# Spreading routing coefficients with matmuls 128 rows deep instead of 48

**Trace summary.** The page is one execution under the profiler, slowest core; times in us unless marked ns, Lnnn a source line. Parts: engine busy times, 40 slices in busy tenths (PEclk is TensorE's granted clock), DMA queues, the critical chain, the costliest instruction groups (busy, mean ns, idle before and its releaser), DMA issues.

```text
span 1268.2 us, 16191 instructions
## 1 busy us (share of the span) xinstructions
PE 1182.9 (93%) x5418; PEld 886.1 (70%) x5418; DVE 872.7 (69%) x1352; ACT 717.4 (57%) x892; POOL 285.9 (23%) x181
## 2 busy tenths in 40 slices
PE   2899999999999999999999999999997899789857
PEld 2677777777777777777777777777776566567635
DVE  6676766666777666667676666676766677757588
ACT  3455556566555565665555656655565444444664
POOL 5422221332111111221111112211111000355324
PEclk9899999999999999999999999999998999879976
DMA  5000000000000000000000000000000000000001
GB/s 163 19 19 19 3 9 0 0 0 0 0 0 0 0 0 0 0 0 0 0 0 0 0 0 0 0 0 1 1 1 1 1 1 1 1 1 1 1 0 34
DMA packets 9109, 8.73 MB, mean 7 GB/s; under 512 B 3026, under 2 KB 7828, under 8 KB 8980
## 3 DMA queue, kind: packets, MB, share of 16 engines
q1 hardware_dynamic: 4756, 6.40, 1.6%
q10 hardware_dynamic: 4320, 1.90, 0.6%
HBM read 7.25 MB, written 1.05 MB: 7 GB/s over the span
## 4 chain that ended last, share of the span: by engine, by line
PE 82%; DVE 10%; ACT 3%; issue 3%; DMA 1%; POOL 1%; ACTq 0%; DVEq 0%; POOLq 0%
PE ps L1090 21%; PE ps L1092 20%; PE ps L1091 20%; PE ps L1123 9%; PE ps L1361 3%; PE ps L1245 2%; PE ps L1376 2%; PE ps L1097 2%; DVE max_part L841 2%; PE ps L1130 1%; DMA x_tok<-in_x_dram 1%; DVE act_lo L973 1%; DVE hidden_sq_sum L1059 1%; PE ps L1299 1%; DVE x_centred L800 1%
## 5 line engine op out<-in xcount | busy, mean ns | idle before, releaser
L539 ACT ACTIVATE p_hi<-ps 128x1024 fp32r<-128x1024 f32 x256 | 263.1, 1028 | 348.7 <-PE ps L1092 348.7
L841 DVE TENSOR_REDUCE max_part<-ps 128x1 f32<-128x512 f32 x512 | 336.7, 684 | 82.0 <-PE ps L1123 81.6
L417 POOL TENSOR_TENSOR p_lo<-p_full,p_hi 128x1024 fp32r<-128x1024 f32 x64 | 152.1, 2400 | 715.5 <-ACT p_full L545 715.5
L545 ACT ACTIVATE p_full<-ps 128x1024 f32<-128x1024 f32 x256 | 260.9, 1019 | 0.0
L850 DVE TENSOR_TENSOR p_lo<-p_full,p_hi 128x1024 fp32r<-128x1024 f32 x192 | 241.4, 1257 | 27.3 <-ACT p_full L545 27.2
L1123 PE MATMUL ps<-ctxT_hi,q_hi 96*128 96x512 f32 x512 | 204.7, 410 | 6.5 <-DVE max_part L841 5.4
L1090 PE MATMUL ps<-p_hi,ctx_hi 128*97 128x512 f32 x512 | 205.4, 401 | 1.7 <-POOL p_lo L417 1.1
L1090 PE MATMUL ps<-q_hi,ctxT_hi 97*128 97x512 f32 x512 | 206.1, 403 | 0.5 <-ACT p_full L545 0.5
L1092 PE MATMUL ps<-q_hi,ctxT_lo 97*128 97x512 f32 x512 | 202.6, 396 | 0.0
L1092 PE MATMUL ps<-p_hi,ctx_lo 128*97 128x512 f32 x512 | 202.4, 395 | 0.0
L1091 PE MATMUL ps<-q_lo,ctxT_hi 97*128 97x512 f32 x512 | 202.0, 395 | 0.0
(11 more groups left out here) (239 smaller groups left out, 1345.4 us busy)
## 6 DMA issues: line engine op xcount, KB each, us to landing
weight_stage<-in_w_dram SPq DMA_DIRECT2D x3, 576.0 KB, 3.7
x_tok<-in_x_dram ACTq DMA_DIRECT2D x4, 256.0 KB, 12.1
out_dram<-x_tok SPq DMA_DIRECT2D x4, 256.0 KB, 2.3
ctxT<-in_ctxT_dram SPq DMA_DIRECT2D x1, 768.0 KB, 8.7
ctx_k<-in_ctx_dram ACTq DMA_DIRECT2D x1, 768.0 KB, 11.3
wq0T<-in_wq_dram SPq DMA_DIRECT2D x1, 512.0 KB, 3.6
wo<-in_wo_dram SPq DMA_DIRECT2D x1, 512.0 KB, 10.1
wk0T<-in_wk_dram SPq DMA_DIRECT2D x1, 384.0 KB, 4.9
```

Source lines behind the costliest of these rows:

```text
L417: pool.tensor_tensor(p_lo[:, j % 4, :], p_f[:, j % 2, :], f32(p_hi[:, j % 4, :]), ALU.subtract).then_inc(pl_pool_done, 1)
L539: nc.scalar.activation(p_hi[:, j % 4, :], src, ACT.Exp, scale=SCORE0).then_inc(ph_done, 1)
L545: nc.scalar.activation(p_f[:, j % 2, :], src, ACT.Exp, scale=SCORE0).then_inc(pf_done, 1)
L841: nc.vector.reduce_max(mx_part[:, k // NC, k % NC:k % NC + 1], ps[:, max_bank(k, first), :], axis=AX).then_inc(mx_read, 1)
```

**Starting point.**

| what | value |
|---|---|
| time, median of 3 (lowest to highest) | 1269.48 us (1269.29 to 1274.58) |
| span of the profiled execution | 1268.2 us |
| TensorE (PE) matmul busy | 1182.9 us, 93% of the span |
| VectorE (DVE) busy | 872.7 us, 69% |
| ScalarE (ACT) busy | 717.4 us, 57% |
| GpSimd (POOL) busy | 285.9 us, 23% |
| chain that ended last | PE 82%, DVE 10%, ACT 3% |
| 1000 to 1080 us: PE, DVE, ACT busy of 80 us | 79.14, 61.86, 35.89 |
| 1000 to 1080 us: granted TensorE clock | 1.00 |

**Reference program.**

```python
scores = softmax(xt @ gate_w.T)              # 16 experts in 4 groups
# the 2 best groups, and of them the 4 best experts; c holds their scores, 0 elsewhere
h1 = einsum('td,edi->tei', xt, w1)           # 16 experts, 64 wide
h3 = einsum('td,edi->tei', xt, w3)
a = silu(h1) * h3
y = einsum('tei,eid,te->td', a, w2, c)
z = silu(xt @ ws1) * (xt @ ws3) @ ws2        # shared expert, 128 wide
out = y + z
```

**Change tried.** Both operands of the coefficient matmul get 128 rows. The table is built on all partitions by the same conditions, so rows past the 48th are zero. The split coefficients are 128 wide for each tile of tokens, zeroed as a whole before the same 32 columns are written. The transposes give 128 rows, and all are copied.

```diff
-        sel = sb("sel", [3 * E, FT - 1, P], F32R)
+        sel = sb("sel", [P, FT - 1, P], F32R)
...
-        sel_a = sbp("sel_hi_rows", [3 * E, FT - 1, P])
-        sel_b = sbp("sel_lo_rows", [3 * E, FT - 1, P])
+        sel_a = sbp("sel_hi_rows", [P, FT - 1, P])
+        sel_b = sbp("sel_lo_rows", [P, FT - 1, P])
...
-        coef2 = sb("coef_split", [P, TT, 3 * E])
-        cT = sb("coef_T", [3 * E, N], F32R)
+        coef2 = sb("coef_split", [P, TT, P])
+        cT = sb("coef_T", [P, N], F32R)
...
-                copy(chunk(cT, n), ps[0:3 * E, 4 + n, :]).then_inc(cT_copied, 1)
+                copy(chunk(cT, n), ps[:, 4 + n, :]).then_inc(cT_copied, 1)
...
-                    last = nc.tensor.transpose(ps[0:3 * E, 4 + n, k * P:(k + 1) * P], coef2[:, n * TC + k, :], ident[:])
+                    last = nc.tensor.transpose(ps[:, 4 + n, k * P:(k + 1) * P], coef2[:, n * TC + k, :], ident[:])
```

**Effect.** The edit saved 0.81% of the run time.

| what | before | after |
|---|---|---|
| time, median (lowest to highest), five runs each | 1271.93 us (1269.29 to 1274.58) | 1261.55 us (1257.71 to 1265.36) |
| ratio | | 0.9919, 95% interval 0.9902 to 0.9936 |
| span of the profiled execution | 1268.2 us | 1256.1 us |
| mean granted TensorE clock of it | 0.965 | 0.972 |

The kernel became 0.8% faster, 10.3 us by the ratio (0.0081 x 1271.93). Two more runs of the kernel before moved its median from 1269.48 to 1271.93.

What follows compares the result with a forecast made beforehand. TensorE was taken to limit the expert layer. Terms: -12.8 + 2.5 + 0.8 + 1.2 + 0.3 = -8.0 us, so 1261.5 us, range 1257 to 1268; faster by over 0.5% 0.65, within 0.5% 0.30, slower 0.05.

Steps and rivals of the forecast that it cites:

- The saving of 0.40 us a matmul, 32 times, 12.8 us: Expert layer: at equal depth each of 32 coefficient matmuls takes an ordinary 0.23 us slot, saving 12.8 us on TensorE's chain.
- 2.5 us to VectorE: Expert layer: shorter repetitions meet VectorE's unchanged passes and the last chunk's normalisation in three places, taking back 2.5 us.
- 0.8 us at its start and end: Start and end of the expert stage, where the chain runs over VectorE: 0.8 us of the saving doesn't arrive.
- 1.2 us for the longer zeroing: Zeroing of split coefficients grows from 768 to 2048 elements a partition, adding some 1.2 us to the path.
- 0.3 for the wider transposes: Turning the coefficients with 128 instead of 48 columns adds perhaps 0.3 us.
- the forecast path: Zeroing of the split coefficients stands ahead of V's zeroing, for which ScalarE's copies wait: some 1.2 us.
- The forecast's way to the other side: Gaps belong to operand change or waits, not depth; nothing saved, zeroing and turning paid, 1271 us; no separate chance given.

**Why the prediction held in its total, and where its terms missed.**

The forecast was 1261.5 us, 8.0 us below the 1269.48 of the first three runs of the kernel before. Measured were 1261.55 us and a ratio of 0.9919, which is 10.3 us off the 1271.93 of all five. So the agreement to 0.05 us is in part luck: the gain was larger than forecast, and the base higher. The main cause of the gain is the one that was forecast. Before, the coefficient matmul with 48 rows stood between 128-row matmuls, and the starts around it were 1.09 us apart where three ordinary slots are 0.70; now they are 0.70. With this matmul alone put back to 48 rows, all else as changed, the kernel took 1272.3 us against 1271.52 before the change (ratio 1.0009, 0.9998 to 1.0019): the whole gain went.

**The saving of 0.40 us a matmul, 32 times, 12.8 us: nearly right in size, too wide in its reason.** The starts show 0.39 us around each of the 29 that stand alone inside the stage, 11.4 us together with waits taken out; the other three stand side by side at its start or close it. But the prediction laid the loss to any depth other than the neighbours' 128. With this matmul at 96 rows the gaps were absent too (82.0 us for the stage, for 82.3 with 128), and with 64 they were as with 48 (90.4 us). So the line runs between 64 and 96 rows. The weight load, elsewhere issued behind the running matmul, came late for the 48-row matmul (11.1 us of idle in 30 places) and for the one behind it (0.25 us of idle). The Trainium skill, page "TensorEngine Tiling (Array Packing)", section "Key Properties", says that changing the tiling mode, not only the tile, drains TensorE, and its section "Available Configurations" lists modes of 128, 64 and 32 rows. By that rule, the trace agrees: a loss on both sides of the matmul with 48 and 64 rows, none with 96 and 128. That the chip takes 48 or 64 rows as another mode is inferred from these starts alone.

**What is given back in the stage, 2.5 us to VectorE and 0.8 us at its start and end: right, with one term missing.** The waits for VectorE grew from about 1.5 to 3.3 us between the first and the last coefficient matmul. The growth lies in the two places there where VectorE puts a residual addition and the layer norm of the last chunk between its passes: about 0.5 us lost in each before, 1.6 after. A third such place lies behind the last coefficient matmul, and the stage's end grew by 0.9 us. That is 2.7 us of 3.3. Missing was the clock: in the profiled run the first matmuls of the stage came 0.43 us apart, at a granted clock of 0.58 from 990 to 995 us, some 1.3 us in all. About half of that would otherwise have been a wait for VectorE: in another execution of the same kernel, with ordinary starts there, the stage took 81.7 us for 82.3. The stage with its end gained 8.1 - 0.9 = 7.2 us where 12.8 - 2.5 - 0.8 = 9.5 was forecast.

**The entry, 1.2 us for the longer zeroing and 0.3 for the wider transposes: the forecast path held, a second one was missed.** The stretch from the attention's last output matmuls to the first transpose grew by 1.9 us and that of the transposes by 0.2, together 2.1 where 1.5 was forecast. ScalarE's copies of V wait for V's zeroing before and after; they started 8.10 us after the output matmuls in place of 7.03, 1.07 us later where 1.2 was forecast, and the copies of the transposed tokens behind them moved as much (10.21 to 11.27). The layer norm was late by the same amount, for another reason: its row mean on VectorE, a TENSOR_SCALAR of 4 elements, took 0.25, 1.32 and 3.02 us when GpSimd's zeroing in front of it was 768, 2048 and 4096 elements, ending with it each time. The prediction had nothing for that. It is why zeroing V first brought no earlier copies (8.68 us after the output matmuls, though V was zero sooner). With that order and the mean as a TENSOR_TENSOR besides, the mean took 0.16 us in the midst of the zeroing, V was copied 6.33 us and the tokens 9.50 us after the output matmuls. Some 0.8 of the 1.9 us were not taken apart. The Trainium skill, page "SBUF — State Buffer", section "Who interferes with whom", says that tensor_scalar can enter a mode that uses a port pair shared with GpSimd, and then has to wait for the whole of an instruction that holds it, and that tensor_tensor contends only with a GpSimd operation that reads; the traces agree, at the three lengths above.

**What the prediction left out: the clock behind the layer.** From the attention's last output matmuls to the key projection the two profiled runs took 129.9 and 124.8 us, a gain of 5.1 us where 8.0 was forecast; a second profile of the changed kernel gives 124.8 us again. The rest came after it: in the profiled run the untouched part to the end took 174.8 us for 180.8, at a mean granted clock of 0.87 for 0.81. The second profile of the changed kernel has 0.81 there and 181.7 us.

How much of the 10.3 us the clock gave is not settled. In 11 runs of the changed kernel, 7 had a mean clock of 0.968 or more (median 1257.9 us) and 4 one of 0.962 to 0.964 (median 1265.0); of the 30 runs of the kernel before that went with the experiments, 3 reached 0.968 (median 1268.2) and 27 did not (median 1271.5). So the gain is 6.5 us among the runs at the lower clock and 10.2 us among those at the higher, of which the kernel before has only three and no profile. What is sure is 5.1 us up to the key projection, less than forecast; the total met the forecast because the part behind it, for which nothing was forecast, became shorter in more than half of the runs.

That the higher clock comes from the change is not shown. For it speaks that 13 of 19 runs with the coefficient matmul at 128 rows had 0.968 or more, with either order of the zeroing and either form of the mean, and 8 of 49 with 48 or 64 rows, the kernel before among them. Against it: with 96 rows, where the stage took the same time within 0.3 us, all four runs had 0.964 or 0.965 and took 1264.3 to 1265.9 us, as the two of the first five runs with 128 rows at 0.964 did (1263.5 and 1265.4). Why the clock was granted stays open.

The forecast's way to the other side, that the gaps belong to a change of operands or to waits and the time ends at 1271 us, did not occur: the operands and waits are the same with 96 and 128 rows as with 48, and only the depth brought the gaps back.

**What to carry to other kernels.**

Where a matmul of 48 or 64 rows stands alone among 128-row ones in a stage that TensorE bounds, look at the starts around it: the 0.39 us lost each time went away with zero rows up to 96 or 128. Filling them to 128 cost 2.1 us once. Count the next engine's slack in the same stage first: here waits for VectorE took back 2.7 of 11.4 us. And look at which small VectorE operations run beside a long GpSimd instruction before making that instruction longer.

**What the runs showed of the hardware that was not expected.**

- 48 and 64 rows cost 0.39 to 0.40 us around the matmul, 96 and 128 none: the step lies between 64 and 96 rows, not at equality with the neighbours.
- A TENSOR_SCALAR of 128x4 elements, 0.17 us otherwise, took 0.25, 1.32 and 3.02 us beside a memset of GpSimd and ended with it; as a TENSOR_TENSOR it took 0.16 us. TENSOR_TENSOR operations of 512 elements kept 0.69 us beside the same memset.
- The same instructions from the key projection to the end took 174.8 us in one execution and 181.7 in another of the same kernel, with mean granted clocks of 0.87 and 0.81 (1.00 and 0.74 between 1120 and 1140 us).
